# Newton steps for head norms and the head scaling, moved from GpSimd to VectorE in a three-part transformer kernel

## The chip, the cores and the metric

The kernel runs on one core of a Trainium2 chip. The metric is device time in microseconds of that core; three runs of the kernel before took 3611.74, 3617.32 and 3626.88 us, median 3617.32 us. Engines are written PE (TensorE), DVE (VectorE), ACT (ScalarE), POOL (GpSimd) and SP (SyncE, which issues the DMAs).

## The reference, cut to what matters

Two branches are added to x of shape (8, 512, 256), all in float32. The change lies in the second one, a hyperbolic ("Poincare ball") attention block. For each row, q, k and v are split into 16 heads of 16 values, and each head is scaled by a factor of its own norm:

```python
def logmap0(x):
    n = _norm(x)
    return jnp.arctanh(jnp.clip(n, EPS, MAX_TANH_ARG)) * x / n
def expmap0(v):
    n = _norm(v)
    return jnp.tanh(n) * v / n
def _to_heads(p):
    t = logmap0(p).reshape(B, S, H, HD) * (BETA_H / BETA_N)
    return expmap0(jnp.transpose(t, (0, 2, 1, 3)))
...
q = _to_heads(plin(xm, w_q, b_q))
k = _to_heads(plin(xm, w_k, b_k))
v = _to_heads(plin(xm, w_v, b_v))
...
scores = jnp.einsum('bhqd,bhkd->bhqk', qt, kt) / math.sqrt(HD)
...
out_h = expmap0(jnp.einsum('bhqk,bhkd->bhqd', attn, vt))
```

The kernel computes this as: square y (the projected q, k, v of 128 rows, 768 wide), sum each head's 16 squares (48 sums) and each of q, k, v's whole row (3 more), take 1/sqrt of these 51 numbers per row, limit them (`min`), and multiply the heads with the results.

## The kernel before, in words

Three parts follow one another: a mixture of experts with a memory attention (`moe_attention`), the ball block (`ball_parts`, `ball_block`), and two layers of windowed attention with a feed-forward (`window_layers`). Data is handled in tiles of 128 rows; the ball block has 32 of them, four to each of the eight sequences.

The order of all work in the ball block is written out by hand. There is a step counter G, and each engine has a function `step(G)` that issues what is due, in fixed order. `tile_due(G, k)` names the tile whose k-th step this is; a tile starts every fourth step. `at(G, n)` is the same for whole sequences, which start every 16 steps. So 16 steps are one sequence's period, in which four tiles of a later sequence are prepared, one sequence attends (16 score and value products, one per step) and an earlier one goes through its update and feed-forward. I write G=5 for "the step with G mod 16 = 5". The first steps (G below -1, with tiles 0 to 3 and the start of tile 4) are interleaved into the end of `moe_attention`; the rest runs in its own block.

One tile takes this way in the kernel before:

- k=1: PE projects q, k, v (L1878); DVE writes y from PSUM (`projected`, L1483 and L1486).
- k=2: ACT squares y (L1337). DVE sums (`ask_heads`, L1491 and L1492) and makes a first guess of 1/sqrt by integer arithmetic (L1033 and L1497). POOL then takes three Newton steps, 12 chained instructions on 128x51 numbers (`inverse_roots`, L1235 to L1238).
- k=4: DVE waits for POOL and limits the factors, four instructions (`limit_heads`, L1031, L1033, L1036, L1507). POOL then multiplies q and k (`scaled_heads`, L1252, into `zp`) and v (L1256, into `vals`).
- k=7: PE turns q and k (L1862), ACT and DVE copy them out (`queries` L1344, `keys` L1514).

POOL's other work in the block is the small power function on 128x4 numbers (`root`, L1219), asked for by DVE through `rins`, and the sum of the squares of the hidden layer (`squares_summed`, L1227 and L1230, tile `acc`), which DVE's `rows2` (L1646) and PE's `hidden_norms` (L1904) wait for. PE writes into three PSUM banks in turn, so each PE job waits until the engine that reads the third job before has freed the bank.

DVE's `step` runs, in this order: `take` (L1520), `limit_heads`, `divide` (L1535), then the updates of other sequences, `keys`, `rows` (L1463, L1465), `hidden` (L1671), `projected`, `ask_heads` and last `invert` (L1524, L1528). Instructions that depend on each other on DVE are chained over a semaphore (`Chain.link`).

Of the kernel before, what the change touches and what calls it, by code (L numbers as in the profile page):

```python
# [897 lines left out]
def ball_parts(nc, io, x1, xs, outer):  # L898
# [313 lines left out]
    def pool_steps(pool):  # L1212
        g = nc.gpsimd
        ch = Chain(pool, g_c, pooled[0])
# [17 lines left out]
        def inverse_roots(q):  # L1232
            pool.wait_ge(hn_ok, q + 1)
            for n in range(3):
                ch.link(g.tensor_tensor(hw[:], routh[:], routh[:], ALU.mult))  # L1235
                ch.link(g.tensor_tensor(hw[:], hw[:], rinh[:], ALU.mult))
                ch.link(g.tensor_scalar(hw[:], hw[:], 1.5, None, ALU.subtract))
                ins = g.tensor_tensor(routh[:], hw[:], routh[:], ALU.mult)  # L1238
                if n < 2:
                    ch.link(ins)  # L1240
            ins.then_inc(nw_ok, 1)

        def scaled_heads(q):
            f, t = divmod(q, NT)
            pool.wait_ge(hf_ok, q + 1)
            if q == 0:
                pool.wait_ge(clear_ok, 3)
            else:
                filled(pool, "zk", q - 1)
                if q == NT:  # L1250
                    pool.wait_ge(clear_ok, 5)
            g.tensor_tensor(zp[:, :, :, 0:DH].rearrange("p s h v -> p (s h) v"), y[:, 0:2 * D].rearrange("p (h v) -> p h v", v=DH),  # L1252
                            hf[:, 0:2 * NH].unsqueeze(2).broadcast_to([P, 2 * NH, DH]), ALU.mult).then_inc(z_ok, 1)
            if f >= 2:
                pool.wait_ge(pv_mm, (f - 1) * S)
            g.tensor_tensor(vals[f % 2][:, t, :, 0:DH], y[:, 2 * D:].rearrange("p (h v) -> p h v", v=DH),  # L1256
                            hf[:, 2 * NH:3 * NH].unsqueeze(2).broadcast_to([P, NH, DH]), ALU.mult).then_inc(z_ok, 1)

        def step(G):
# [6 lines left out]
            if tile_due(G, 4) is not None:  # L1266
                scaled_heads(tile_due(G, 4))
            if tile_due(G, 2) is not None:
                inverse_roots(tile_due(G, 2))
            pooled[0] = ch.base + ch.n  # L1270
# [1569 lines left out]
```

## Time and profile before

| | |
|---|---|
| median of the three runs | 3617.32 us |
| the profiled execution | 3617.32 us, its span 3615.5 us |
| PE busy | 3373.9 us, 93% of the span |
| DVE busy | 2133.1 us, 59% |
| ACT busy | 1697.8 us, 47% |
| POOL busy | 561.4 us, 16% |

The span is the time from the first to the last instruction. The ball block's own part lies between about 1220 and 2100 us; tiles 0 to 3 are prepared from about 1115 us on, and the last tile is done by about 1855 us. Outside 1115 to 1870 us the change touches nothing. A busy PE is the sign of a kernel bound by its matrix products; where PE is idle, the row behind names the instruction that it waited for.

### The profile page before, as it was taken

The page shows a single profiled execution, that of the slowest core. Times are in us where ns is not written, and L with a number is a line of the kernel's source. Part 1 is how long each engine was busy: PE and PEld are TensorE (multiplying, and loading weights), DVE is VectorE, ACT ScalarE, POOL GpSimd, SP SyncE. Part 2 cuts the span into 40 slices and gives each one's busy share as a digit, 9 for nine tenths or more (in the row PEclk, how much of TensorE's full clock was granted, in tenths as well). Part 3 has the DMA queues.
Part 4 walks back from the last instruction along what each step waited for, and adds up shares of the span by engine and source line. Part 5 has one row for each costly group of instructions (what it writes and reads, how often), then busy time and mean ns, then how long its engine had stood idle before and what let it go on. Part 6 is the DMA issues. An engine that isn't in the chain of part 4 may idle for free. (4 is left out here: it accounts for less than half of the span.)

```text
span 3615.5 us, 51727 instructions
## 1 busy us (share of the span) xinstructions
PE 3373.9 (93%) x18082; PEld 1905.3 (53%) x18082; DVE 2133.1 (59%) x6268; ACT 1697.8 (47%) x3271; POOL 561.4 (16%) x698
## 2 busy tenths in 40 slices
PE   8999999999996789999998658999999999999999
PEld 3455555555555434544444435555555555555554
DVE  3243333343346567777666558777777777777773
ACT  2233333333333466556555335555555555555552
POOL 0000000000002334344432211111111111111110
PEclk8999999999998899999999879999999999999999
DMA  4110110101100200000000030000000000000000
GB/s 178 54 62 30 39 54 30 58 33 35 56 10 16 78 8 8 16 7 16 13 11 12 14 133 18 21 21 21 21 21 21 21 27 27 27 27 27 19 22 20
DMA packets 77987, 120.48 MB, mean 33 GB/s; under 512 B 10224, under 2 KB 66315, under 8 KB 72608
## 3 DMA queue, kind: packets, MB, share of 16 engines
q1 hardware_dynamic: 77728, 117.17, 9.5%
q8 instruction: 146, 2.39, 0.3%
q14 instruction: 113, 0.93, 0.1%
HBM read 96.13 MB, written 16.83 MB: 31 GB/s over the span
## 5 line engine op out<-in xcount | busy, mean ns | idle before, releaser
L2637 PE MATMUL wps<-w_wqkv,w_hT 128*128 128x512 f32 x768 | 376.8, 615 | 3.1 <-DMA w_wo<-in_wwo 3.1
L2675 PE MATMUL wps<-w_xnT,w_w 128*128 128x512 f32 (+1 forms) x768 | 351.5, 598 | 24.6 <-DVE w_xnT L2500 20.4
L2259 POOL TENSOR_TENSOR w_rn<-w_n,w_mhalf 128x16 f32<-128x16 f32 x64 | 187.5, 2930 | 1095.8 <-DVE w_n L2437 1095.8
L1219 POOL TENSOR_TENSOR b_routs<-b_rins,b_expo 128x4 f32<-128x4 f32 x88 | 90.8, 1033 | 1495.4 <-DVE b_rins L1439 1495.4
L2287 ACT ACTIVATE w_pr<-w_sm,w_nmx,w_rn 128x256 f32<-128x256 f32 (+1 forms) x512 | 286.9, 564 | 10.0 <-DVE w_nmx L2418 9.4
L2675 PEld LDWEIGHTS wps<-w_xnT,w_w 128*128 128x128 f32 (+1 forms) x768 | 133.2, 178 | 217.4 <-issue 193.7
L656 PE MATMUL ps<-xT,b_late 128*128 128x512 f32 x512 | 245.8, 602 | 0.0
L672 PE MATMUL ps<-hid,b_late 128*128 128x512 f32 x512 | 240.8, 592 | 0.0
L2274 ACT ACTIVATE w_pT<-wps 128x512 f32<-128x512 f32 (+1 forms) x128 | 69.6, 544 | 328.8 <-PE wps L2584 328.8
L1284 ACT ACTIVATE bb_pr<-ps 128x1024 f32<-128x1024 f32 x128 | 130.4, 1019 | 175.9 <-PE ps L1814 175.5
L2637 PEld LDWEIGHTS wps<-w_wqkv,w_hT 128*128 128x128 f32 x768 | 137.4, 192 | 131.2 <-issue 126.1
L298 ACT ACTIVATE hid<-ps,rb 128x512 f32<-128x512 f32 x128 | 88.0, 687 | 222.8 <-PE ps L656 222.6
L2687 PE MATMUL wps<-w_w,w_h2T 128*128 128x256 f32 (+1 forms) x768 | 190.1, 392 | 1.8 <-issue 1.8
L2413 DVE CUSTOM_DVE_ANT_0 w_sm<-wps,w_wmask 128x256 f32<-128x256 f32 (+1 forms) x512 | 168.9, 386 | 33.8 <-issue 32.6
L2687 PEld LDWEIGHTS wps<-w_w,w_h2T 128*128 128x128 f32 (+1 forms) x768 | 137.4, 189 | 61.9 <-issue 48.6
L672 PEld LDWEIGHTS ps<-hid,b_late 128*128 128x128 f32 x512 | 97.1, 190 | 121.9 <-issue 121.5
L510 DVE TENSOR_REDUCE mx<-ps 128x8 f32<-128x512 f32 x32 | 22.1, 692 | 217.0 <-PE ps L753 217.0
L2296 ACT ACTIVATE w_qkr<-wps 128x512 f32<-128x512 f32 x128 | 76.5, 597 | 155.1 <-PE wps L2637 154.8
L1897 PE MATMUL ps<-bb_uT,bb_wf 128*128 128x512 f32 x256 | 123.3, 622 | 23.7 <-DVE bb_fT L1671 14.0
L2584 PEld LDWEIGHTS wps<-w_ident,w_pr 128*128 128x128 f32 x896 | 101.0, 141 | 77.3 <-issue 52.1
L407 DVE TENSOR_TENSOR hid<-hid,wm 128x512 f32<-128x512 f32 x128 | 88.3, 691 | 89.0 <-ACT hid L298 88.0
L2428 DVE TENSOR_SCALAR w_pr<-w_pr,w_ri 128x256 f32<-128x256 f32 (+1 forms) x512 | 137.6, 333 | 4.6
(330 smaller groups left out, 6766.3 us busy)
## 6 DMA issues: line engine op xcount, KB each, us to landing
b_late<-in_ew SPq DMA_DIRECT2D x32, 1024.0 KB, 6.8
w_xa<-xs SPq DMA_DIRECT2D x16, 512.0 KB, 3.9
w_xin<-xs SPq DMA_DIRECT2D x64, 128.0 KB, 3.8
xT<-in_xT SPq DMA_DIRECT2D x8, 512.0 KB, 3.7
xres<-in_x SPq DMA_DIRECT2D x32, 128.0 KB, 2.2
x<-x1t SPq DMA_DIRECT2D x32, 128.0 KB, 1.7
b_mod<-ada SPq DMA_DIRECT2D x16, 256.0 KB, 3.0
xs<-bb_wb SPq DMA_DIRECT2D x8, 512.0 KB, 2.8
```

Of the source, the lines that this page charges most:

```text
L656: ins = te.matmul(ps[:, G % 2], w1[:, k, j % M1 * P:(j % M1 + 1) * P], xT[:, b % 2, k], start=(k == 0), stop=(k == KD - 1))
L672: ins = te.matmul(ps[:, 2 + c], w2[:, j % M1, c * P:(c + 1) * P], hid[:, G % 4], start=(j == 0), stop=(j == J - 1))
L1284: a.activation(pr[:, G % 2, 0:2], ps[:, SC:SC + 2], ACT.Exp, scale=DH ** -0.5).then_inc(p_ok, 1)
L1897: ins = te.matmul(to, wf1[:, k, m * P:(m + 1) * P], uT2[:, k], start=(k == 0), stop=(k == KD - 1))
L2259: g.tensor_tensor(rn[:, i % 2, t], n2[:, n % 2, 1], mhalf[:], ALU.pow).then_inc(nr_ok, 1)
L2287: ins = a.activation(pr[:, j, lo:], sm[:, j, lo:], ACT.Exp, bias=nmx[:, G % 2, j:j + 1], scale=rn[:, i % 2, t, h:h + 1], accum_out=rs[:, G ...
L2413: ins = v.tensor_tensor_reduce(out=sm[:, j, lo:], in0=ps[:, g, c2 * 256 + lo:c2 * 256 + 256], in1=wmask[:, lo:], scale=1.0, scalar=-3.0e38 ...
L2428: ins = v.tensor_scalar(pr[:, j, lo:], pr[:, j, lo:], ri[:, G % 2, j:j + 1], None, ALU.mult)
L2584: ins = te.transpose(ps[:, 2 + g, (2 * c2 + k) * P:(2 * c2 + k + 1) * P], pr[:, j, k * P:(k + 1) * P], ident[:])
L2637: ins = te.matmul(to, hT[:, i % 2, k, t * P:(t + 1) * P], wqkv[:, i // B, k, s * 512:(s + 1) * 512], start=(k == 0), stop=(k == KD - 1))
L2675: ins = te.matmul(to[0:n], w1[:, i // B, k, lo:lo + n], xnT[:, k], start=(k == 0), stop=(k == KD - 1))
L2687: ins = te.matmul(to[:, a * D:(a + 1) * D], h2T[0:n, m, t * P:(t + 1) * P], w2[0:n, i // B, m], start=(m == 0), stop=(m == MH - 1))
```

## The change

POOL no longer takes part in the head factors. `inverse_roots` and `scaled_heads` are gone, with the buffer `hw` and four semaphores (`hf_ok`, `hn_ok`, `nw_ok`, `g_c`). The first guess and the three Newton steps now run on DVE in `ask_heads`, at k=2 as before; a Newton step has three instructions in place of four, the guess three in place of two. `limit_heads` moves from k=4 to k=5 and multiplies the heads itself, and the factor 1/R goes into the product for v.

```diff
-            if q:
-                dve.wait_ge(nw_ok, q)
-                dve.wait_ge(hf_ok, q)
-            s.ts(rinh[:], hn[:], EPS * EPS, 0.5, ALU.max, ALU.mult)
-            v.tensor_scalar(routh[:].bitcast(I32), rinh[:].bitcast(I32), -0.5, float(0x5F3759DF - (1 << 22)), ALU.mult, ALU.add).then_inc(hn_ok, 1)
+            s.ts(rinh[:], hn[:], EPS * EPS, None, ALU.max)
+            s.ts(routh[:].bitcast(I32), rinh[:].bitcast(I32), 1, None, ALU.arith_shift_right)
+            s.ts(routh[:].bitcast(I32), routh[:].bitcast(I32), -1.0, float(0x5F3759DF), ALU.mult, ALU.add)
+            for _ in range(3):
+                s.tt(hn[:], rinh[:], routh[:], ALU.mult)
+                ch.link(v.scalar_tensor_tensor(out=hn[:], in0=hn[:], scalar=-0.5, in1=routh[:], op0=ALU.mult, op1=ALU.mult))
+                ins = v.scalar_tensor_tensor(out=routh[:], in0=hn[:], scalar=1.5, in1=routh[:], op0=ALU.add, op1=ALU.mult)
+                ch.link(ins)
 
         def limit_heads(q):
-            dve.wait_ge(nw_ok, q + 1)
-            s.ts(routh[:], routh[:], -C, None, ALU.mult)
-            s.ts(routh[:, 3 * NH:], routh[:, 3 * NH:], 1.0, R, ALU.min, ALU.mult)
-            if q:
-                dve.wait_ge(z_ok, 2 * q)
...
+            f, t = divmod(q, NT)
+            s.ts(hf[:], routh[:], C, None, ALU.mult)
+            s.ts(hf[:, 3 * NH:], hf[:, 3 * NH:], 1.0, R, ALU.min, ALU.mult)
+            s.tt(hf[:, 0:3 * NH].rearrange("p (s h) -> p s h", s=3), hf[:, 0:3 * NH].rearrange("p (s h) -> p s h", s=3),
+                 hf[:, 3 * NH:].unsqueeze(2).broadcast_to([P, 3, NH]), ALU.min)
+            if q == 0:
+                dve.wait_ge(clear_ok, 3)
+            else:
+                if q == NT:
+                    dve.wait_ge(clear_ok, 5)
+                filled(dve, "zk", q - 1)
+            v.tensor_tensor(zp[:, :, :, 0:DH].rearrange("p s h v -> p (s h) v"), y[:, 0:2 * D].rearrange("p (h v) -> p h v", v=DH),
+                            hf[:, 0:2 * NH].unsqueeze(2).broadcast_to([P, 2 * NH, DH]), ALU.mult).then_inc(z_ok, 1)
+            if f >= 2:
+                dve.wait_ge(pv_mm, (f - 1) * S)
+            v.scalar_tensor_tensor(out=vals[f % 2][:, t, :, 0:DH], in0=y[:, 2 * D:].rearrange("p (h v) -> p h v", v=DH),
+                                   scalar=1.0 / R, in1=hf[:, 2 * NH:3 * NH].unsqueeze(2).broadcast_to([P, NH, DH]),
+                                   op0=ALU.mult, op1=ALU.mult).then_inc(z_ok, 1)
...
-            if tile_due(G, 4) is not None:
-                limit_heads(tile_due(G, 4))
+            if tile_due(G, 5) is not None:
+                limit_heads(tile_due(G, 5))
```

On DVE, at the end of step G=5 (tile 18), the kernel before has this between the head sums and `divide`, the multiply that writes `bb_oT`:

```order
L1491 TENSOR_REDUCE b_hn<-b_ysq 128x48
L1492 TENSOR_REDUCE b_hn<-b_hn 128x3
L1033 TENSOR_SCALAR b_rinh<-b_hn 128x51
L1497 TENSOR_SCALAR b_routh<-b_rinh 128x51
L1535 TENSOR_TENSOR bb_oT<-bb_raw,ps 128x512
```

At the same place of the changed kernel, with its own line numbers:

```order
L1457 TENSOR_REDUCE b_hn<-b_ysq 128x48
L1458 TENSOR_REDUCE b_hn<-b_hn 128x3
L1030 TENSOR_SCALAR b_rinh<-b_hn 128x51
L1030 TENSOR_SCALAR b_routh<-b_rinh 128x51
L1032 TENSOR_SCALAR b_routh<-b_routh 128x51
L1035 TENSOR_TENSOR b_hn<-b_rinh,b_routh 128x51
L1464 SCALAR_TENSOR_TENSOR b_hn<-b_hn,b_routh 128x51
L1465 SCALAR_TENSOR_TENSOR b_routh<-b_hn,b_routh 128x51
...
L1514 TENSOR_TENSOR bb_oT<-bb_raw,ps 128x512
```

The last three instructions ahead of the dots come three times, so ten instructions are added ahead of `divide`.

On DVE, from G=11 into G=12 (the factors of tile 19), the kernel before has `limit_heads` behind `keys` and nothing between `take` (`bb_raw`) and `rows2`:

```order
L1514 COPY b_late<-ps 128x4x128
L1031 TENSOR_SCALAR b_routh<-b_routh 128x51
L1033 TENSOR_SCALAR b_routh<-b_routh 128x3
L1036 TENSOR_TENSOR b_hf<-b_routh 128x48
L1507 TENSOR_SCALAR b_hf<-b_hf 128x16
...
L1671 TENSOR_SCALAR bb_fT<-ps,bb_bf 128x512 x2
L1520 COPY bb_raw<-ps 128x512
L1036 TENSOR_TENSOR b_cols<-b_cols,b_routs 128x4
L1031 TENSOR_SCALAR b_mod<-b_mod 128x256
L1646 SCALAR_TENSOR_TENSOR bb_fsq<-bb_xb,b_mv,b_mod 128x256
```

The changed kernel has there:

```order
L1650 TENSOR_SCALAR bb_fT<-ps,bb_bf 128x512 x2
L1499 COPY bb_raw<-ps 128x512
L1030 TENSOR_SCALAR b_hf<-b_routh 128x51
L1032 TENSOR_SCALAR b_hf<-b_hf 128x3
L1035 TENSOR_TENSOR b_hf<-b_hf 128x48
L1480 TENSOR_TENSOR b_late<-b_y,b_hf 128x32x16
L1484 SCALAR_TENSOR_TENSOR b_late<-b_y,b_hf 128x16x16
L1035 TENSOR_TENSOR b_cols<-b_cols,b_routs 128x4
L1030 TENSOR_SCALAR b_mod<-b_mod 128x256
L1625 SCALAR_TENSOR_TENSOR bb_fsq<-bb_xb,b_mv,b_mod 128x256
```

The limit has moved behind `take`, ahead of `rows2`, and the two head products have joined it (`b_late` is the buffer that holds `zp` and one of the two `vals`).

## Rows read from the trace of the kernel before

**Rows 1.** Windows: stretch, length, busy us (instructions) of each engine, PEclk, DMA.
```profile
1115.00:1240.00 125.00, 87.84 (x644) 58.29 (x642) 79.07 (x216) 41.79 (x66) 41.33 (x88) 0.81 0.18 61
1505.00:1560.00 55.00, 47.81 (x240) 22.14 (x239) 47.01 (x143) 33.43 (x60) 26.05 (x45) 0.94 0.07 20
1560.00:1608.00 48.00, 47.50 (x281) 27.94 (x280) 29.32 (x116) 28.08 (x61) 16.14 (x31) 1.00 0.02 6
1608.00:1711.00 103.00, 94.11 (x523) 48.69 (x522) 76.98 (x260) 63.16 (x123) 42.13 (x75) 1.00 0.05 14
```

**Rows 2.** Timeline of PE: start, us, line, form, [idle before <-releaser].
```profile
1519.00 1.14 PE L1814 MATMUL ps<-bb_qT,bb_kT 32*128 32x512 f32 x8 [1.71 <-ACT bb_pr L1285]
1528.70 3.70 PE L1897 MATMUL ps<-bb_uT,bb_wf 128*128 128x512 f32 x8 [1.23 <-DVE b_y L1483]
1542.13 1.98 PE L1897 MATMUL ps<-bb_uT,bb_wf 128*128 128x512 f32 x4 [1.07 <-DVE b_late L1514]
1554.11 1.30 PE L1904 MATMUL ps<-b_ones,bb_acc 128*128 128x1 f32 x8 [2.30 <-DVE b_y L1483]
```

**Rows 3.** Timeline of DVE, 1505 to 1565 us.
```profile
1506.62 0.75 DVE L1671 TENSOR_SCALAR bb_fT<-ps,bb_bf 128x512 f32<-128x512 f32 x1 [0.97 <-PE ps L1897]
1507.49 0.36 DVE L1036 TENSOR_TENSOR b_cols<-b_cols 128x4 f32<-128x4 f32 x2
1511.59 0.49 DVE L1036 TENSOR_TENSOR b_cols<-b_cols 128x4 f32<-128x4 f32 x2
1517.15 1.82 DVE L1036 TENSOR_TENSOR b_cols<-b_cols 128x4 f32<-128x4 f32 x3
1543.00 1.19 DVE L1036 TENSOR_TENSOR b_hf<-b_routh 128x48 f32<-128x48 f32 x1
1544.90 0.55 DVE L1036 TENSOR_TENSOR b_cols<-b_cols 128x4 f32<-128x4 f32 x3
1551.38 0.48 DVE L1646 SCALAR_TENSOR_TENSOR bb_fsq<-bb_xb,b_mv,b_mod 128x256 f32<-128x256 f32 x1 [2.64 <-POOL bb_acc L1230]
```

**Rows 4.** Groups by form, DVE, 1000 to 1880 us: count, busy us, mean ns, idle.
```profile
L1483 DVE SCALAR_TENSOR_TENSOR b_y<-ps,b_lim,b_bqkv 128x512 f32<-128x512 f32 x32 | 24.0, 748 | 24.4 <-PE ps L1878 22.9 <-POOL bb_val L1256 1.0 <-issue 0.3
L1031 DVE TENSOR_SCALAR b_routh<-b_routh 128x51 f32<-128x51 f32 x32 | 11.2, 350 | 21.6 <-POOL b_routh L1238 19.3 <-PEq L59 2.2
L1497 DVE TENSOR_SCALAR b_routh<-b_rinh 128x51 int32<-128x51 int32 x32 | 6.1, 190 | 1.1
L1507 DVE TENSOR_SCALAR b_hf<-b_hf 128x16 f32<-128x16 f32 x32 | 5.6, 175 | 1.1
```

**Rows 5.** Groups by form, DVE, 1240 to 1880 us.
```profile
L1535 DVE TENSOR_TENSOR bb_oT<-bb_raw,ps 128x512 f32<-128x512 f32 x27 | 18.4, 683 | 12.5 <-PE ps L1844 12.5
L1486 DVE SCALAR_TENSOR_TENSOR b_y<-ps,b_lim,b_bqkv 128x256 f32<-128x256 f32 x26 | 12.5, 479 | 0.3
```

**Rows 6.** Timeline of POOL at the end of that stretch, and earlier.
```profile
1517.32 1.06 POOL L1252 TENSOR_TENSOR b_late<-b_y,b_hf 128x512 f32<-128x512 f32 x1 [1.12 <-DVE b_hf L1507]
...
1546.95 1.06 POOL L1252 TENSOR_TENSOR b_late<-b_y,b_hf 128x512 f32<-128x512 f32 x1
1547.96 0.62 POOL L1256 TENSOR_TENSOR b_late<-b_y,b_hf 128x256 f32<-128x256 f32 x1
1548.54 2.73 POOL L1230 TENSOR_TENSOR bb_acc<-bb_acc,bb_fsq 128x512 f32<-128x512 f32 x2
```

**Rows 7.** Timeline of DVE and PE in other places.
```profile
1152.40 1.09 PE L741 MATMUL ps<-b_ident,ktok 128*128 128x128 f32 x4 [7.25 <-DVE att L566]
1411.28 0.56 DVE L1031 TENSOR_SCALAR b_routh<-b_routh 128x51 f32<-128x51 f32 x1 [2.17 <-POOL b_routh L1238]
1574.37 0.69 DVE L1520 COPY bb_raw<-ps 128x512 f32<-128x512 f32 x1 [5.56 <-issue]
1585.90 0.69 DVE L1535 TENSOR_TENSOR bb_oT<-bb_raw,ps 128x512 f32<-128x512 f32 x1 [0.55 <-PE ps L1844]
1588.79 3.62 PE L1853 MATMUL ps<-bb_wo,bb_oT 128*128 128x256 f32 x16
1592.82 0.21 DVE L1036 TENSOR_TENSOR b_hf<-b_routh 128x48 f32<-128x48 f32 x1
```

More of the change, by code:

```diff
@@ L935, in ball_parts @@
     hf = keep("hf", [P, HW])
-    hw = keep("hw", [P, HW])
     rinh = keep("rinh", [P, HW])
@@ L964, in ball_parts @@
     s_mm, p_ok, pv_mm, raw_ok = sem("s_mm"), sem("p_ok"), sem("pv_mm"), sem("raw_ok")
-    rcp_ok, w_ok, hf_ok, hn_ok, nw_ok, g_c = (sem(n) for n in ("rcp_ok", "w_ok", "hf_ok", "hn_ok", "nw_ok", "g_c"))
+    rcp_ok, w_ok = sem("rcp_ok"), sem("w_ok")
     th1_ask, th1_ok, th2_ask, th2_ok = sem("th1_ask"), sem("th1_ok"), sem("th2_ask"), sem("th2_ok")
@@ L975, in ball_parts @@
     FX, FW = cols[:, 20], cols[:, 21]
-    chained, pooled, asks, turn = [0], [0], [0], [0]
+    chained, asks, turn = [0], [0], [0]
     def X(c):
@@ L1213, in pool_steps @@
         g = nc.gpsimd
-        ch = Chain(pool, g_c, pooled[0])
         def root(kind, n):
@@ L1230, in squares_summed @@
                 g.tensor_tensor(acc[:], acc[:], fsq[:, m % 2], ALU.add).then_inc(acc_ok, 1)
[L1232 to L1257, printed above, removed]
         def step(G):
@@ L1265, in step @@
                 root(*asked)
-            if tile_due(G, 4) is not None:
[L1267 to L1270, printed above, removed]
             if among(G, F1):
@@ L1492, in ask_heads @@
             ch.link(v.tensor_reduce(hn[:, 3 * NH:], hn[:, 0:3 * NH].rearrange("p (s h) -> p s h", s=3), AX.X, ALU.add))
-            if q:
-                dve.wait_ge(nw_ok, q)
-                dve.wait_ge(hf_ok, q)
-            s.ts(rinh[:], hn[:], EPS * EPS, 0.5, ALU.max, ALU.mult)
-            v.tensor_scalar(routh[:].bitcast(I32), rinh[:].bitcast(I32), -0.5, float(0x5F3759DF - (1 << 22)), ALU.mult, ALU.add).then_inc(hn_ok, 1)
-        def limit_heads(q):
-            dve.wait_ge(nw_ok, q + 1)
-            s.ts(routh[:], routh[:], -C, None, ALU.mult)
-            s.ts(routh[:, 3 * NH:], routh[:, 3 * NH:], 1.0, R, ALU.min, ALU.mult)
-            if q:
-                dve.wait_ge(z_ok, 2 * q)
-            s.tt(hf[:, 0:3 * NH].rearrange("p (s h) -> p s h", s=3), routh[:, 0:3 * NH].rearrange("p (s h) -> p s h", s=3),
-                 routh[:, 3 * NH:].unsqueeze(2).broadcast_to([P, 3, NH]), ALU.min)
-            v.tensor_scalar(hf[:, 2 * NH:3 * NH], hf[:, 2 * NH:3 * NH], 1.0 / R, None, ALU.mult).then_inc(hf_ok, 1)
+            s.ts(rinh[:], hn[:], EPS * EPS, None, ALU.max)
@@ L1710, in step @@
                 take(group_due(G, 0))
-            if tile_due(G, 4) is not None:
-                limit_heads(tile_due(G, 4))
+            if tile_due(G, 5) is not None:
+                limit_heads(tile_due(G, 5))
             if group_due(G, 2) is not None:
```

## The prediction, on record before the changed kernel ran

> **What bounds the kernel now.** I read the page first (PE busy 93%, DVE 59%, POOL 16%): PE bounds the kernel as a whole, so more DVE work costs only where PE waits for DVE. The windows show where that is. One period of 16 steps, 1608 to 1711 us, has PE busy 94.11 of 103 us, and the period before it splits into two halves [rows 1]: from 1505 to 1560 us PE is idle for 7.2 us and DVE busy for 47.01 of 55; from 1560 to 1608 us PE is busy for 47.50 of 48 and DVE for 29.32. The reader is to see a heavy half, in which DVE sets the pace (G=5 to 12), and a light half, in which PE does. The timelines confirm it: DVE waits for PE last at 1506.62 and then has no wait until 1551.38, where it waits 2.64 us for POOL's `acc` [rows 3], and in between PE stops four times, for 1.71, 1.23, 1.07 and 2.30 us, each time for DVE or for ACT, which itself was held by DVE's `rows` [rows 2]. So a microsecond added to DVE in the heavy half is a microsecond of the end time, and one added in the light half is nearly free. The pattern comes six times with tile work in it (starting near 1323, 1401, 1505, 1608, 1711 and 1813 us). The third place is the overlap with the first part, 1115 to 1240 us: PE busy 87.84 of 125 and DVE 79.07, with PE once 7.25 us behind DVE [rows 1, 7]; neither is full, they wait for each other in turn.
>
> **The price of a tile.** The trace has no `scalar_tensor_tensor` of 51 numbers. It has a `tensor_scalar` of 51 at 0.19 us [rows 4], a `tensor_tensor` of 48 at 0.21 [rows 7], and `scalar_tensor_tensor` of 512 and 256 at 0.748 and 0.479 [rows 4, 5]: 1.05 ns for each number, so 0.479 - 205 x 0.00105 = 0.26 us at 51. Bounds 0.21 and 0.48; I take 0.26. A link of the chain adds 0.03 to 0.04. One Newton step is 0.25 + 2 x 0.30 = 0.85 us, three are 2.55, the additional shift is 0.22: `ask_heads` grows by 2.8 us (2.5 at the low bound, 4.1 at the high one). In `limit_heads` four instructions went, about 0.22 + 0.20 + 0.25 + 0.18 = 0.85 us without a disturbance; now there are three (0.67), a product of 512 (0.683, by L1535) and one of 256 (0.479, by L1486), about 1.75 with the overlap of the two ends [rows 4, 5]. Per tile DVE gets 2.8 + 0.9 = 3.7 us more, for 32 tiles 118 us. POOL loses the 12 Newton instructions and 1.06 + 0.62 us of products [rows 6], none of which is on the path except as said below.
>
> **What DVE gets back.** First, waits: in `limit_heads` it waited 19.3 us in total for POOL's Newton steps, in ten places [rows 4]; most of these lie in the start-up and the light halves, but two, of 2.16 and 2.17 us, lie in the first and second heavy stretch (the second in [rows 7]). Second, collisions: three chained instructions on 128x4 numbers take 0.55 us, but 1.82 us at 1517.15, just when POOL's product L1252 and then L1256 run [rows 3, 6]: 1.27 us lost. The same pair, two instructions, takes 0.36 us alone and 0.49 beside POOL's Newton steps [rows 3]; some twelve such small losses make 0.9 us in the heavy stretch. Those 2.2 us come back. A `tensor_tensor` of 48 that takes 0.21 alone takes 1.19 at 1543.00 [rows 3]; that is beside POOL's `acc` sums, which stay, so I count this loss as moved and not as gone.
>
> The Trainium skill, in "SBUF — State Buffer", section "Who interferes with whom", says that a DVE instruction with two SBUF inputs and a GpSimd instruction that reads SBUF exclude each other for a whole instruction. By that rule the new Newton instructions and head products on DVE (all with two SBUF inputs) and POOL's `acc` sums would now block each other in turn, up to 1.3 us for each `acc` instruction that meets them; the rows at 1517.15 and 1543.00 agree with it.
>
> **The sum of a heavy stretch**, G=5 to 12: two `ask_heads` (G=5, 9), +5.6; two `limit_heads` gone (G=7, 11), -1.7; one `limit_heads` with products (G=8), +1.7; collisions gone, -2.2. That is +3.4 us. The second `limit_heads` with products (G=12) I cost at nothing: it stands between `take` and `rows2`, where DVE waits 2.64 us for `acc`, which starts at 1548.54 only after POOL's two products and would now start up to 1.68 us earlier [rows 3, 6]. Its 1.75 us and a collision with `acc` fill that hole and no more. If the hole were gone, it would cost 1.75 to 3 us. In the first two stretches the 2.2 us wait for POOL also goes: +1.2 each. Together 4 x 3.4 + 2 x 1.2 = 16 us. Bounds: with the high price of the small instructions 6 x 6 = 36; if PE's and ACT's own chain hid half, 8.
>
> **The light half.** `take` has 5.56 us of idle time ahead of it, so DVE enters G=0 and G=4 with nothing pending [rows 7], and `limit_heads` behind it delays `projected` by about 1 us, for which PE has other work. `ask_heads` at G=1 ends some 2.8 us later and pushes `divide`, which starts at 1585.90 after 0.55 us of idle, to about 1588.6 to 1589.3; PE starts L1853, which needs it, at 1588.79 without a wait [rows 7]. So PE waits about 0.7 us, in six periods 4 us; bounds 0 and 12. At G=13 the same push falls into DVE's slack behind `rows2`.
>
> **The overlap, 1115 to 1240 us.** Five `ask_heads` and four `limit_heads` are added, 17.4 us, less some 5 us of collisions: 12 us. DVE is busy there for 63% of the time [rows 1]; I take half, 6 us. Bounds 0 and 12. In the start-up behind it, POOL's Newton latency goes from a path that PE hardly waits on: 0.
>
> Sum: 16 + 4 + 6 = **+26 us**. The profiled execution took 3617.32 us (span 3615.5 and 1.8 us around it), which is also the median, so the forecast is 3643 us, slower by 0.7%.
>
> **The rivals.**
> 1. *It hides.* PE's idle time in the heavy half may not be DVE's throughput but a few single waits, of which the new order lengthens only one or two, and `rows2` may start earlier than I think because `acc` does. For it: PE is 93% busy, and ACT has waits in the same places. Against it: DVE has no wait in 45 us. Then +1 us per period and 3 to 6 elsewhere: 3617 + 10 = 3627 us.
> 2. *Faster.* The exclusion between DVE and POOL and the round trips decide. At `rows2` `acc` could be 1.7 us earlier; the 2.2 us of collisions and, in two stretches, 2.2 us of waiting go too. Place: the end of each heavy stretch, where PE waits 2.30 us on L1904. It decides if the added Newton instructions fall where DVE was blocked anyway, that is if DVE's added busy time per heavy stretch stays below 2.2 + 1.7 us. Then 6 x -1.7 - 2 x 2.2 - 5 (overlap) = -20, so 3597 us. Against it: the additions sum to 5.6 us of chained instructions in a stretch without a gap.
> The Trainium skill has the rule for this rival in the section named above; by it alone the collisions fall, but `acc` stays as a partner in them.
> 3. *DVE bounds everything.* If the collisions between `acc` and the new instructions come on top and the light half has less slack than it shows: 118 - 28 (collisions) - 19.3 (waits) = +70, 3687 us. Against it: DVE is busy for only 29.32 of 48 us in the light half [rows 1]. Beside it, PEclk is 0.94 in 1505 to 1560 and 0.81 in the overlap, where PE is less busy, against 1.00 later [rows 1]; a less busy PE could lose clock in more places and add some us of its own.
>
> **How the numbers follow.** About half a per cent, 18 us, is what a measurement can tell from no change. Forecast (3630 to 3660 us) 0.5; it hides (3617 to 3634) 0.28; faster 0.09; DVE bounds (over 3660) 0.13. A part of the forecast's low end is under 3635 and counts as no change. So slower by over 0.5%: 0.60, within: 0.31, faster: 0.09. The range takes in most of the hiding case and the lower part of the last: 3612 to 3668 us; the likeliest case alone is 3630 to 3660.
>
> **What would show it.** In the changed profile: `scalar_tensor_tensor` of 51 at 0.26 us, `ask_heads` 2.8 us longer; the period near 1608 us some 4 us longer than 103; PE's waits on ACT L1285's and `keys`' counterparts longer by 2 to 3 us in the heavy half; `rows2` with no wait for `acc`; the 1.27 us collision beside the old product gone, and one of about 1.2 us within the Newton steps or the head products. The prediction is wrong if the period stays at 103 us or shrinks, if `rows2` still waits for `acc`, or if the light half grows by more than 2 us.

## The result, and the profile after

The changed kernel took 3677.34 us (median of four runs, 3676.51 to 3678.23); the kernel before, on the same chip, 3617.83 us (four runs, 3611.74 to 3626.88). The ratio is 1.0163, 95% interval 1.0146 to 1.0179: slower by 59.5 us where 26 were forecast. The direction was right, the size was not. The profiled execution took 3681.4 us.

The first lines of the page of the kernel after (busy us, share of the span, instructions):

```profile
span 3679.6 us, 51595 instructions
PE 3405.7 (93%) x18082; PEld 1915.6 (52%) x18082; DVE 2207.2 (60%) x6620; ACT 1698.4 (46%) x3271; POOL 383.3 (10%) x250
```

The span grew by 64.1 us, but PE's share stayed at 93%: its 18082 matmuls took 3405.7 us in place of 3373.9. Of the 64.1 us 32.3 are idle time of PE and 31.8 are the same matmuls taking longer. Not all of that is the change's: behind the last copy into `bb_raw`, where both kernels do the same work, the same 7580 matmuls took 6.0 us longer in this execution. The stretch behind it, before and then after (length, busy us (instructions) of PE, PEld, DVE, ACT, POOL, then PEclk and DMA):

```profile
1957.91:3615.50 1657.59, 1539.77 (x7580) 922.93 (x7580) 1128.61 (x3521) 834.67 (x1864) 242.27 (x110) 0.98 0.09 28
2017.43:3679.60 1662.17, 1545.79 (x7580) 926.06 (x7580) 1128.66 (x3521) 834.06 (x1864) 241.97 (x110) 0.97 0.09 28
```

Up to there the kernel after is 59.5 us behind, 33.7 of them idle time of PE and 25.9 longer matmuls. My sum knew only the first kind.

To place the loss I compare the start of `take` (the copy into `bb_raw`, 32 of them, numbered from 0) in both traces. The first starts 13.4 us later than before, the ninth (number 8) 38.0, the 16th 42.3, the 24th 54.2, the last 59.5 us later. So there are three parts: 13.4 us are lost in the overlap with the first part of the kernel; 24.6 us in the start-up, from the first to the ninth `take`, where the first two sequences attend and no earlier sequence has a feed-forward; 21.5 us in all the rest.

Windows of the kernel before over the start-up (stretch, length, busy us (instructions) of PE, PEld, DVE, ACT, POOL, then PEclk and DMA):

```profile
1242.00:1292.00 50.00, 45.41 (x290) 18.45 (x286) 23.70 (x61) 29.33 (x41) 18.57 (x44) 0.94 0.02 6
1292.00:1353.00 61.00, 50.54 (x318) 23.45 (x314) 44.58 (x173) 39.48 (x68) 22.28 (x48) 0.97 0.03 8
1353.00:1392.00 39.00, 36.56 (x224) 18.79 (x220) 27.87 (x93) 26.69 (x46) 15.63 (x33) 0.95 0.03 8
```

The same stretches of the kernel after, cut at the same `take`s (numbers 0, 3, 6 and 8):

```profile
1256.00:1314.00 58.00, 48.42 (x286) 19.29 (x278) 30.82 (x90) 29.33 (x41) 1.96 (x2) 0.85 0.02 5
1314.00:1384.00 70.00, 55.53 (x322) 25.97 (x322) 52.07 (x208) 39.69 (x68) 6.25 (x7) 0.89 0.02 7
1384.00:1430.00 46.00, 39.31 (x224) 20.02 (x220) 30.65 (x112) 26.54 (x46) 3.79 (x4) 0.89 0.02 7
```

The start-up took 150 us before and 174 after. PE's idle time in it went from 17.5 to 30.7 us and its busy time from 132.5 to 143.3, at a clock of 0.85 to 0.89 where it had 0.94 to 0.97. DVE is busy for no more than 65% (113.5 of 174 us), and yet that is where the kernel loses most.

A later period, cut at `take` 12, 14 and 16, before:

```profile
1496.00:1547.00 51.00, 45.61 (x230) 18.45 (x223) 44.55 (x145) 31.56 (x58) 21.94 (x39) 0.97 0.06 19
1547.00:1599.00 52.00, 49.70 (x291) 31.69 (x289) 31.49 (x115) 30.73 (x64) 20.25 (x37) 0.97 0.03 9
```

and after, with the overlap behind it, which was 125 us long in [rows 1]:

```profile
1534.00:1591.00 57.00, 48.45 (x228) 19.12 (x228) 49.64 (x168) 32.36 (x59) 13.92 (x13) 0.88 0.06 17
1591.00:1642.00 51.00, 49.96 (x300) 30.85 (x292) 36.92 (x136) 30.04 (x63) 6.59 (x7) 1.00 0.03 9
1115.00:1253.00 138.00, 90.51 (x642) 58.97 (x640) 89.61 (x277) 41.46 (x66) 6.14 (x6) 0.77 0.16 55
```

By the `take`s this heavy half grows by 4.8 us and the light half behind it by -0.4 (the windows are cut at whole us, so each can be a us off). PE loses in the heavy half both by idle time and by longer matmuls. The overlap grows by 13.4 us, of which 10.6 are idle time of PE. All four later periods together, `take` 12 to 28, before and after:

```profile
1496.00:1900.00 404.00, 371.84 (x2054) 192.93 (x2047) 282.38 (x923) 238.86 (x464) 152.77 (x267) 0.98 0.04 13
1534.00:1960.00 426.00, 386.90 (x2062) 197.39 (x2058) 317.30 (x1083) 239.94 (x464) 77.12 (x71) 0.94 0.04 12
```

Cut exactly at the `take`s, the four periods grow by 20.9 us: PE's idle time by 6.9 (32.2 to 39.1) and the time of the same 2054 matmuls by 14.0 (372.4 to 386.4), at a clock of 0.94 in place of 0.98.

PE's waits in the start-up (what waited, for whom: us in total, times, longest). Kernel before, 1242 to 1392 us:

```profile
PE ps L1814 <- ACT bb_pr L1285: 14.8, 14, 3.2
PE ps L1853 <- DVE bb_oT L1535: 1.5, 2, 0.9
```

Kernel after, the same work, 1256 to 1430 us:

```profile
PE ps L1793 <- ACT bb_pr L1251: 15.8, 11, 3.9
PE ps L1832 <- DVE bb_oT L1514: 6.7, 2, 3.5
PE ps L1848 <- DVE bb_oT L1514: 5.4, 4, 1.4
PE ps L1793 <- DVE bb_kT L1493: 3.1, 1, 3.1
```

The waits for ACT are about as long as before in total, 1.0 us more. What is new are those for `divide` (`bb_oT`) and `keys` (`bb_kT`), which stand behind the Newton steps in DVE's queue. One such place in the timelines of the kernel after (start, us, engine, line, form, [idle before <-releaser]), DVE first:

```profile
1324.09 0.95 DVE L1457 TENSOR_REDUCE b_hn<-b_ysq 128x48 f32<-128x768 f32 x1 [1.53 <-ACT b_ysq L1303]
1325.99 0.21 DVE L1035 TENSOR_TENSOR b_hn<-b_rinh,b_routh 128x51 f32<-128x51 f32 x1
...
1327.96 0.21 DVE L1465 SCALAR_TENSOR_TENSOR b_routh<-b_hn,b_routh 128x51 f32<-128x51 f32 x1
1328.20 0.69 DVE L1514 TENSOR_TENSOR bb_oT<-bb_raw,ps 128x512 f32<-128x512 f32 x1
...
1329.04 5.33 PE L1832 MATMUL ps<-bb_wo,bb_oT 128*128 128x256 f32 x16 [3.49 <-DVE bb_oT L1514]
...
1336.64 3.62 PE L1832 MATMUL ps<-bb_wo,bb_oT 128*128 128x256 f32 x16
```

The same product in the kernel before:

```profile
1303.04 3.69 PE L1853 MATMUL ps<-bb_wo,bb_oT 128*128 128x256 f32 x16 [0.92 <-DVE bb_oT L1535]
```

`divide` waits behind the head sums, which wait for ACT's squares, and now behind nine Newton instructions as well (2.2 us, 1325.99 to 1328.20). PE stands for 3.49 us in place of 0.92, and then its 16 matmuls take 5.33 us in place of 3.69; the same 16 take 3.62 at 1336.64, after work without a gap. The second loss comes with the first: the clock granted between 1329 and 1335 us is 0.72, and between 1276 and 1281 us, behind a stop of 2.39 us, 0.50, which is the lower of the two levels (1.2 of 2.4 GHz). The windows, and PE's row at 1276:

```profile
1276.00:1281.00 5.00, 5.00 (x12) 1.95 (x13) 1.58 (x4) 2.94 (x7) 0.00 (x0) 0.50 0.22 52
1329.00:1335.00 6.00, 5.96 (x24) 4.31 (x24) 4.04 (x19) 0.20 (x1) 0.00 (x0) 0.72 0.01 1
...
1276.00 2.09 PE L1793 MATMUL ps<-b_late 32*128 32x512 f32 x8 [2.39 <-ACT bb_pr L1251]
```

The second way goes over ACT. In the kernel after `rows` (L1431) came late, and ACT's queue, with the exponentials in it, stood behind it. The same place, before and then after:

```profile
1328.30 0.42 ACT L1293 ACTIVATE b_junk<-b_late 128x256 f32<-128x256 f32 x1 [1.55 <-DVE b_late L1465]
1330.78 1.14 PE L1814 MATMUL ps<-bb_qT,bb_kT 32*128 32x512 f32 x8 [1.96 <-ACT bb_pr L1285]
```

```profile
1357.93 0.48 DVE L1431 SCALAR_TENSOR_TENSOR b_late<-b_late,b_cols,b_mod 128x256 f32<-128x256 f32 x1
1358.45 0.42 ACT L1259 ACTIVATE b_junk<-b_late 128x256 f32<-128x256 f32 x1 [4.03 <-DVE b_late L1431]
1360.93 2.09 PE L1793 MATMUL ps<-bb_qT,bb_kT 32*128 32x512 f32 x8 [3.09 <-ACT bb_pr L1251]
```

PE waits 3.09 us in place of 1.96, and its eight score matmuls take 2.09 us in place of 1.14.

### The profile page after: what moved, and what is told of

Same layout as the page of the kernel before. It is cut to its first block and busy times, and to the rows that moved or that the text cites. A ratio compares the mean times of both kernels' runs of the same rounds, so it can differ in the third digit from the quotient of the medians.

```text
span 3679.6 us, 51595 instructions
## 1 busy us (share of the span) xinstructions
PE 3405.7 (93%) x18082; PEld 1915.6 (52%) x18082; DVE 2207.2 (60%) x6620; ACT 1698.4 (46%) x3271; POOL 383.3 (10%) x250
## 3 DMA queue, kind: packets, MB, share of 16 engines
q8 instruction: 146, 2.39, 0.3%
## 5 line engine op out<-in xcount | busy, mean ns | idle before, releaser
L2654 PE MATMUL wps<-w_xnT,w_w 128*128 128x512 f32 (+1 forms) x768 | 352.5, 599 | 24.5 <-DVE w_xnT L2479 20.3
L1876 PE MATMUL ps<-bb_uT,bb_wf 128*128 128x512 f32 x256 | 139.1, 689 | 31.8 <-DVE bb_fT L1650 14.4
```

What stands on the lines that cost most here:

```text
L1876: ins = te.matmul(to, wf1[:, k, m * P:(m + 1) * P], uT2[:, k], start=(k == 0), stop=(k == KD - 1))
L2654: ins = te.matmul(to[0:n], w1[:, i // B, k, lo:lo + n], xnT[:, k], start=(k == 0), stop=(k == KD - 1))
```

## The experiments

The theory after the first look: *place*. The nine Newton instructions stand at the end of step k=2, ahead of the next step's `divide`, the small values for ACT, `keys` and `rows`. What they push is the loss. Its rival: *load*, any 3.3 us per tile more on DVE costs this much, wherever it stands. Two more rivals were the head products and the later place of the limit, and POOL's share in the collisions. All ratios are against the kernel before on the same chip. The table at the end of this section has the shifts of `take` for all of them.

**Which half of the change is it? `e1_newton_pool`** gives the Newton steps back to POOL (DVE makes the guess in its old form of two instructions) and keeps the limit and the head products on DVE:

```diff
-            for _ in range(3):
-                s.tt(hn[:], rinh[:], routh[:], ALU.mult)
...
+            v.tensor_scalar(routh[:].bitcast(I32), rinh[:].bitcast(I32), -0.5, float(0x5F3759DF - (1 << 22)), ALU.mult, ALU.add).then_inc(hn_ok, 1)
...
         def limit_heads(q):
+            dve.wait_ge(nw_ok, q + 1)
```

> Half of the change: the Newton steps stay on POOL at k=2, the limit and the two products move to DVE at k=5. Theory A (the loss of the changed kernel, +59.5 us, comes from the Newton instructions, because they stand in DVE's queue ahead of divide and keys): within 10 us of before, 3608 to 3628 us, and the 1.27 us collision beside the product is gone. Theory B (DVE's total work counts, wherever it stands): the products and limits are a quarter of the added 3.7 us per tile, so +15 us, 3633 us. Theory C (moving the limit from k=4 to k=5 is what costs, since DVE's products now stand behind take): +40 us or more.

Measured: 3615.06 us, ratio 0.9983 (0.9974 to 0.9993).

**`e2_products_pool`** is the other half: Newton steps on DVE, `limit_heads` at k=4 and both products on POOL.

```diff
-            if tile_due(G, 5) is not None:
-                limit_heads(tile_due(G, 5))
+            if tile_due(G, 4) is not None:
+                limit_heads(tile_due(G, 4))
...
+            g.tensor_tensor(zp[:, :, :, 0:DH].rearrange("p s h v -> p (s h) v"), y[:, 0:2 * D].rearrange("p (h v) -> p h v", v=DH),
```

> The other half: Newton on DVE in ask_heads, the limit at k=4 and the two products on POOL as before. Theory A: nearly the whole loss, +45 to +60 us, 3663 to 3678 us. Theory B: three quarters of it, +45 us. Theory C: under +15 us.

Measured: 3677.41 us, 1.0156 (1.0139 to 1.0173). The Newton half carries the whole loss; the products on DVE, with some 1.1 us per tile, cost nothing measurable, and neither does the limit's move to k=5.

**Place or load? `e3_newton_late`** runs the same instructions, the nine of the Newton steps one step later, as the last work of DVE's step k=3, where `divide` and `keys` are not behind them.

```diff
             s.ts(routh[:].bitcast(I32), routh[:].bitcast(I32), -1.0, float(0x5F3759DF), ALU.mult, ALU.add)
+
+        def newton_heads(q):
             for _ in range(3):
...
                 ask_heads(tile_due(G, 2))
+            if tile_due(G, 3) is not None:
+                newton_heads(tile_due(G, 3))
```

> The changed kernel with the same instructions, only the nine Newton instructions stand one step later: at the end of DVE's step k=3 (behind divide and keys) instead of k=2. Theory A: the waits of PE for divide and keys in the start-up go (1.3 to 3.5 us each), so at least 25 of the 59.5 us come back: 3630 to 3652 us. Theory B: nothing changes, 3670 to 3680 us, since DVE has the same work. A clock that falls with PE's idle time (granted 0.85 to 0.89 in the start-up of the changed kernel against 0.94 to 0.97 before) would follow the idle time and rise again.

Measured: 3644.28 us, 1.0066 (1.0049 to 1.0082), 33 us less than the changed kernel with the same instructions. Its windows over the start-up, cut at the same `take`s:

```profile
1256.00:1304.00 48.00, 43.43 (x278) 18.21 (x274) 30.82 (x92) 28.59 (x40) 2.01 (x2) 0.95 0.03 6
1304.00:1368.00 64.00, 54.66 (x326) 25.33 (x325) 51.81 (x208) 42.03 (x72) 6.40 (x7) 0.94 0.03 7
1368.00:1406.00 38.00, 35.12 (x223) 18.11 (x225) 30.32 (x112) 25.08 (x45) 3.63 (x4) 0.97 0.02 8
```

and its longest wait of PE for `divide` in the same stretch, 1256 to 1406 us:

```profile
PE ps L1836 <- DVE bb_oT L1516: 2.2, 2, 1.3
```

The start-up is back at 150 us though DVE is as busy in it as in the changed kernel (112.95 against 113.54 us), the clock is back at 0.94 to 0.97, and the waits for `divide` fell from 12.1 us (6.7 and 5.4) to 2.2. In the start-up, then, this much load costs nothing and its place everything. The profiled run of `e3_newton_late`, 3657.52 us, was 13.2 above the median, so the start-up's 24.7 us are shown, and where the other 8 or so of the 33 came from is not.

**`e4_before_load`** adds load to the kernel before: ten chained instructions on 51 numbers, their results unused, at the end of `ask_heads`; POOL keeps all its work.

```diff
+            s.ts(dum[:, 0], hn[:], 1.0, None, ALU.max)
+            for _ in range(3):
+                s.tt(dum[:, 1], dum[:, 0], dum[:, 0], ALU.min)
+                ch.link(v.scalar_tensor_tensor(out=dum[:, 1], in0=dum[:, 1], scalar=1.0, in1=dum[:, 0], op0=ALU.min, op1=ALU.min))
+                ch.link(v.scalar_tensor_tensor(out=dum[:, 0], in0=dum[:, 1], scalar=1.0, in1=dum[:, 0], op0=ALU.min, op1=ALU.min))
```

> The kernel before, with ten additional chained DVE instructions on 51 numbers at the end of ask_heads, whose result nothing uses: DVE gets the load of the Newton steps at the same place, and POOL keeps all its work. It is the price without the return. Theory A: at least as slow as the changed kernel, 3680 to 3700 us, since the collisions with POOL (2.2 us in each heavy stretch, 13 us in six) and the waits for POOL are not given back. If the removal of POOL's work gave nothing back, it equals e2, about 3670 us.

Measured: 3694.99 us, 1.021 (1.0193 to 1.0228). The loss is there again, with POOL's part as before, and it is 17.6 us more than `e2_products_pool`, where POOL no longer does Newton steps. From `take` 12 to the last 34.2 us are lost in the one and 20.3 in the other, 3.5 us for each of the four later periods. But the added instructions run just beside POOL's Newton steps here, which in no other kernel of this case happens, and they are longer than the real ones for it (busy us, mean ns | idle):

```profile
L1502 DVE SCALAR_TENSOR_TENSOR b_dum<-b_dum 128x51 f32<-128x51 f32 x96 | 26.9, 280 | 3.3
```

With 278 and 266 ns for the other two forms, the nine take 2.47 us per tile where the real ones take 1.91 (212 ns each). So 0.57 us per tile, or 2.3 of the 3.5 us of a period, is a loss that this run made itself. What the relief of POOL returns is not shown by it; some 1.2 us per period are left.

**`e5_newton_mid`** puts the nine instructions into step k=3 too, but right behind `divide`, ahead of the small updates, `keys` and `rows`.

```diff
                 divide(group_due(G, 2))
+            if tile_due(G, 3) is not None:
+                newton_heads(tile_due(G, 3))
```

> The changed kernel with the nine Newton instructions at k=3 between divide and the other work, ahead of keys (in e3_newton_late they stood behind both). If the wait of PE for divide alone carries the start-up loss, this equals e3, 3640 to 3650 us. If keys, which free a PSUM bank and feed the scores, carries a good part of it, it lies in between, 3652 to 3668 us.

Measured: 3677.2 us, 1.0153 (1.0136 to 1.017), no better than the changed kernel and slower than either case that I expected. The waits for `divide` are as short as in `e3_newton_late` (2.2 us), but those for ACT's exponentials (12.0 us there) and `keys` (0.8) grew. In the start-up, 1253 to 1420 us:

```profile
PE ps L1797 <- ACT bb_pr L1251: 20.6, 12, 4.6
PE ps L1797 <- DVE bb_kT L1495: 3.0, 1, 3.0
```

So `divide` alone isn't the point.

**`e12_newton_keys`**, run last, has them directly behind `keys`, still ahead of `rows`:

```diff
                 keys(tile_due(G, 7))
+            if tile_due(G, 3) is not None:
+                newton_heads(tile_due(G, 3))
```

> The changed kernel with the nine Newton instructions at k=3 directly behind keys (in e5 they stood ahead of the small updates and of keys, in e3 behind rows and hidden, at the end of the step). If what stands between divide and keys carries the loss that e5 kept (keys itself and the small values that ACT waits for ahead of its exponentials): near e3, 3640 to 3655 us. If rows, behind it, carries it (ACT squares its result before the next exponentials): near e5, 3665 to 3680 us.

Measured: 3654.24 us, 1.0095 (1.0078 to 1.0111). Between `divide` and the end of `keys` stand 23 us (3677.2 to 3654.24), behind `keys`, in `rows` and the rest, 10 (to 3644.28).

**`e8_all_late`** moves the head sums and the guess along to the end of k=3:

```diff
-            if tile_due(G, 2) is not None:
-                ask_heads(tile_due(G, 2))
             if tile_due(G, 3) is not None:
-                newton_heads(tile_due(G, 3))
+                ask_heads(tile_due(G, 3))
```

> The changed kernel with all of ask_heads (sums, guess and Newton steps) at the end of DVE's step k=3. Theory A: 1.4 us more are taken from the place ahead of divide than in e3, so it is as fast as e3 or faster, 3625 to 3645 us. DVE's total work is that of the changed kernel, so theory B says 3677 us. What stays over before is the overlap with the first part and the heavy stretches, where DVE has no gap.

Measured: 3647.28 us, 1.0079 (1.0062 to 1.0096), no gain over `e3_newton_late` and 2 us above what I expected: the sums, 1.2 us, did not stand in the way of anything more.

**How does the loss grow? `e7_one_step`** is the changed kernel with one Newton step in place of three; two refinements are left out.

```diff
-            for _ in range(3):
+            for _ in range(1):
```

> The changed kernel with one Newton step instead of three (the factors are less exact; two refinements of 1/sqrt are left out): six chained instructions less, 1.5 us per tile by their measured 0.21 us and link. If each microsecond ahead of divide costs the same, the loss falls by 1.5 of 2.3 us, to about 20 us: 3640 us. If there is a slack of 0.5 to 1 us ahead of divide, and only what is beyond it costs, it falls to under 10 us: 3620 to 3630 us.

Measured: 3629.61 us, 1.0027 (1.0018 to 1.0037). Six of nine instructions, 1.5 us per tile, carry 48 us (3677.34 to 3629.61), about as much as 32 tiles x 1.5 us. With the clock's share in it that is a loss of about one for one in the mean; the first step, the additional shift, the limit and the products together cost the 9.5 us that remain against the kernel before on its chip. So the loss is not even: of the two cases expected, the one with some slack ahead of `divide` came out.

**Is the low clock a loss of its own? `e9_fill`** puts six matmuls of 512 columns in front of the product that waits for `divide`, in the first two sequences (the trace shows each as two, 12 in all).

```diff
         def project(b, p):
-            emptied(pe, "bc", b * G4 + G4 - 1)
             to, ready = claim(f"wo{p}", b)
+            if b < 2 and p == 0:
+                for _ in range(6):
+                    te.matmul(to, ident[:], wo[:, 0:2].rearrange("p g d -> p (g d)"), start=True, stop=True)
+            emptied(pe, "bc", b * G4 + G4 - 1)
```

> The changed kernel with six matmuls of 128x512 more on PE ahead of its wait for divide, in the first project job of the first two sequences (at 1329.04 and 1418.27 of the changed kernel PE was idle there for 3.49 and 3.16 us and its 16 matmuls then took 5.33 and 5.09 us, against 3.62 for the same 16 a little later). Their result is overwritten by the real ones. If the lower clock follows PE's idle time: the 16 matmuls take 3.6 to 3.7 us at both places, and the kernel is some 3 us faster although PE does 2.7 us more at each. If the clock falls for another reason, they still take over 5 us.

Measured: 3688.99 us, 1.0194 (1.0178 to 1.0209), by the ratios 11 us slower than the changed kernel where 3 us faster was expected. The test missed its design: PE's wait lay in the bank's claim, which `divide` frees, so the fillers stood behind the stop and not in it.

```profile
1327.66 7.11 PE L1830 MATMUL ps<-bb_wo,b_ident 128*128 128x512 f32 x12 [3.39 <-DVE bb_oT L1514]
1334.61 3.62 PE L1835 MATMUL ps<-bb_wo,bb_oT 128*128 128x256 f32 x16
```

It still shows something: what comes first after the idle time is what runs slowly. The clock granted between 1327 and 1334 us, under the fillers, is 0.76, and from 1334 to 1339 us 1.00; the product behind them takes 3.62 us in place of 5.33. It doesn't show what the kernel would take with a busy PE; a filler that runs in the stop was not tried.

**Is there a better order?** With the Newton steps on POOL, **`e6_sums_late`** moves `ask_heads` and POOL's steps to k=3, at the end:

```diff
-            if tile_due(G, 2) is not None:
-                inverse_roots(tile_due(G, 2))
+            if tile_due(G, 3) is not None:
+                inverse_roots(tile_due(G, 3))
...
-            if tile_due(G, 2) is not None:
-                ask_heads(tile_due(G, 2))
+            if tile_due(G, 3) is not None:
+                ask_heads(tile_due(G, 3))
```

> e1 (Newton on POOL, products on DVE) with the head sums and the first guess at the end of DVE's step k=3 instead of k=2, so that nothing of the head work stands ahead of divide and keys, and DVE doesn't wait there for ACT's squares either. Theory A (place in the queue decides): faster than before, 3590 to 3612 us. If before had enough slack at this place: equal to e1, 3612 to 3620 us. If the head sums come so late that POOL's result is late for the limit at k=5: slower than e1.

Measured: 3627.57 us, 1.002 (1.001 to 1.0029), slower than `e1_newton_pool`. POOL then gets its work so late that `limit_heads` waits for it (22.2 us in 13 places, against 1.5 us in 2), and `invert` behind it on DVE. The longest new wait of PE in the start-up:

```profile
PE ps L1836 <- DVE bb_rcx L1520: 7.7, 3, 4.7
```

**`e10_limit_late`** is `e1_newton_pool` with `limit_heads` directly ahead of `projected`:

```diff
-            if tile_due(G, 5) is not None:
-                limit_heads(tile_due(G, 5))
             if group_due(G, 2) is not None:
...
+            if tile_due(G, 5) is not None:
+                limit_heads(tile_due(G, 5))
             if tile_due(G, 1) is not None:
```

> e1 (Newton on POOL, products on DVE) with limit_heads still in step k=5, but directly ahead of projected instead of directly behind take, so that in the heavy stretch result, rows and rows2 come before it. If the place ahead of these costs in e1: 3600 to 3612 us. If it is hidden in e1 (rows2 waits for acc anyway): the same, 3612 to 3620 us.

Measured: 3621.56 us, 1.001 (1.0001 to 1.0019), by the ratios some 10 us worse than `e1_newton_pool` and outside both cases expected: behind `rows` and `rows2`, the limit and the products cost.

**`e11_sums_next`** takes `ask_heads` out of the end of k=2 and puts it directly behind `divide` in k=3, so that `divide` no longer stands behind the head sums and POOL gets its work early enough:

```diff
                 divide(group_due(G, 2))
+            if tile_due(G, 3) is not None:
+                ask_heads(tile_due(G, 3))
```

> e1 with ask_heads directly behind divide at k=3 (in e6 it stood at the end of that step and POOL was late for k=5). divide then doesn't wait for ACT's squares and the head sums, 1.4 us and more; the rest of step k=3 comes as late as in e1, and POOL's result is 1 to 2 us later than in e1. If divide's place carries: 3600 to 3612 us. If only what stands behind divide counts (keys, rows, the values that ACT waits for), as e5 says: no change against e1, 3612 to 3620 us.

Measured: **3602.27 us**, 0.9948 (0.9934 to 0.9962), 17 us below the kernel before and the fastest of all. DVE and PE at the place shown above:

```profile
1294.93 0.68 DVE L1527 TENSOR_TENSOR bb_oT<-bb_raw,ps 128x512 f32<-128x512 f32 x1
1296.42 0.95 DVE L1473 TENSOR_REDUCE b_hn<-b_ysq 128x48 f32<-128x768 f32 x1 [0.81 <-ACT b_ysq L1319]
...
1297.71 3.62 PE L1845 MATMUL ps<-bb_wo,bb_oT 128*128 128x256 f32 x16
```

`divide` runs first, DVE then waits 0.81 us for ACT's squares where nothing that PE needs at once is behind it, and PE starts without a stop.

By the shifts of `take` against the kernel before, in us, in each kernel's profiled run: overlap is the shift of number 0, start-up that of number 8 less that of 0, the rest that of the last less that of 8. Each line is one execution, and a few us of difference say nothing. That of `e3_newton_late` is 13.2 us above its median (by the medians its loss is 23.5 us), so its overlap and rest together are about 13 us too high.

| kernel | overlap | start-up | rest | sum |
|---|---|---|---|---|
| my forecast | 6 | 2 | 18 | 26 |
| after | 13.4 | 24.6 | 21.5 | 59.5 |
| e2_products_pool | 14.2 | 23.9 | 21.9 | 59.9 |
| e4_before_load | 14.5 | 24.5 | 37.6 | 76.7 |
| e9_fill | 12.1 | 35.0 | 18.1 | 65.2 |
| e5_newton_mid | 10.2 | 17.5 | 31.6 | 59.3 |
| e12_newton_keys | 6.4 | 7.3 | 21.2 | 34.9 |
| e3_newton_late | 13.8 | -0.1 | 23.2 | 36.9 |
| e8_all_late | 9.5 | -4.6 | 23.0 | 28.0 |
| e7_one_step | 0.5 | 9.1 | -2.5 | 7.1 |
| e1_newton_pool | -1.1 | -2.7 | -0.2 | -3.9 |
| e6_sums_late | -1.3 | -1.0 | 9.6 | 7.2 |
| e10_limit_late | -1.0 | -2.5 | 6.9 | 3.4 |
| e11_sums_next | -5.0 | -5.5 | -8.3 | -18.7 |

The table splits the cause. The start-up column falls from 24.6 to about 0 with the place of the nine instructions and DVE's work unchanged: that part is place. The rest column stays at 21 to 23 us for four of the five places (31.6 ahead of `keys` is the fifth; the 23.2 of `e3_newton_late` is not firm) and is near zero with POOL doing the steps or with a third of them. That is how load would look: none of the five places got rid of it. The waits say the same. In the changed kernel PE waits for `divide` in the later periods too (1534 to 1960 us),

```profile
PE ps L1848 <- DVE bb_oT L1514: 13.6, 7, 2.8
```

and in `e8_all_late` that wait is gone, but the one for `hidden` (`bb_fT`) is 11.3 us there, and PE's idle time over the same four periods is 38.5 us, hardly less than the 39.1 of the changed kernel.

## Why the prediction was off, by its own steps

- **Start-up: the step that failed.** I put 0 for the start-up in the sum, with 1.2 us in each of the first two heavy stretches, of which the first lies in it, and 0.7 in a light half: 2 us. It was 24.6. I had asked there only whether PE waits for POOL's Newton latency, which it hardly does, and not what stands behind the additional instructions on DVE. I then gave the first two stretches a *smaller* price than the others, as the wait for POOL was going. By the trace a third of DVE's time was free there, and a low share says nothing of slack at one place in the queue. `e3_newton_late` shows it: the same instructions cost 24.6 us there in one place and nothing in the other. Slack is where the next engine doesn't wait for the queue behind.
- **The later periods.** From `take` 12 on, four periods: forecast 4 x (3.4 + 0.7) = 16.4 us, measured 20.9 (4.4, 6.0, 5.8 and 4.7). The stretch from 8 to 12, forecast at 1.9, gave 0.6. The mis-sized term is the heavy stretch, 3.4 against 4.8, 4.4, 4.2 and 3.1 by the `take`s. And that although its first part was smaller than I had it: a `scalar_tensor_tensor` of 51 takes 0.212 us, my lower bound and not the 0.26 I took, so `ask_heads` grew by 2.4 us and not 2.8. What I had left out of the sum is the clock (0.88 in place of 0.97 in the first of these heavy stretches). It is the larger part: of the 20.9 us only 6.9 are idle time of PE, which is all that my 16.4 stood for, and 14.0 are slower matmuls. That the two sums lie near each other is in part luck. How much of the 14.0 is the Newton steps' own isn't settled: in `e1_newton_pool` the same matmuls took 8.3 us longer than before, with 3.0 us less idle time. The light halves gave -0.4 and three times 1.6, where I had 0.7, and over 2 would have been a sign against me. One sign failed: I expected longer waits of PE for ACT in the heavy half, and over the four periods they fell from 8.5 to 1.6 us; the wait for `divide` came in their place.
- **The overlap.** Forecast 6 (bounds 0 and 12), measured 13.4, above my upper bound. "I take half" had no row behind it: DVE's busy time up to the first `take` grew by 11.1 us (80.9 to 92.0), and the stretch grew by more than that. `e7_one_step` has 0.5 there, so two of the three Newton steps carry nearly all of it. The stretch doesn't tell place from load: the shift is 13.4 and 13.8 for two places and 6.4 for a third, and what decides between them stays open.
- **Collisions and `acc`.** This mechanism was right, and its size too. `rows2` has no wait for `acc` any more, and a collision of the limit with `acc` took the place of the one with the products:

```profile
1589.99 2.69 POOL L1228 TENSOR_TENSOR bb_acc<-bb_acc,bb_fsq 128x512 f32<-128x512 f32 x2 [0.50 <-ACT bb_fsq L1323]
...
1591.53 1.18 DVE L1032 TENSOR_SCALAR b_hf<-b_hf 128x3 f32<-128x3 f32 x1
1594.46 0.48 DVE L1625 SCALAR_TENSOR_TENSOR bb_fsq<-bb_xb,b_mv,b_mod 128x256 f32<-128x256 f32 x1
```

  Three numbers per row take 1.18 us beside POOL's sum, against 0.19 for 51 alone. By what DVE's instructions took over those of the same form undisturbed, added up from 1000 to 1960 us, the collisions fell from 57 to 30 us; in the four later periods they fell from 31 to 23, 2.0 us for each where I had put 2.2. Groups by form, DVE (busy us, mean ns | idle), of the kernel before and then after:

```profile
L1704 DVE SCALAR_TENSOR_TENSOR bb_wb<-b_xa,b_cols,bb_wb 128x256 f32<-128x256 f32 x8 | 6.7, 892 | 0.0
```

```profile
L1683 DVE SCALAR_TENSOR_TENSOR bb_wb<-b_xa,b_cols,bb_wb 128x256 f32<-128x256 f32 x8 | 3.3, 479 | 0.0
L1480 DVE TENSOR_TENSOR b_late<-b_y,b_hf 128x512 f32<-128x512 f32 x32 | 22.1, 692 | 1.1
L1464 DVE SCALAR_TENSOR_TENSOR b_hn<-b_hn,b_routh 128x51 f32<-128x51 f32 x96 | 20.3, 212 | 3.3
```

  So one collision with `acc` that I had not counted is gone (892 to 479 ns), as the limit and the products now stand there in its place, and the head product has the 0.69 us of the sum. It was no lack of relief, then, that made the forecast too low. The Trainium skill, "SBUF — State Buffer", section "Who interferes with whom", has the exclusion of DVE and GpSimd; the rows with 892 and 479 ns agree with it. As the prediction says of this rule, `acc` stayed as a partner in the collisions.
- **The rivals.** Rival 3 came nearest in time, 3687 us, by a mechanism that isn't the one: DVE doesn't bound everything, as `e3_newton_late` with the same DVE work is 33 us faster, and the products on DVE are free. What I wrote beside it, that a less busy PE could lose clock and "add some us of its own", was no side remark but up to 25.9 of the 59.5 us. Rival 1 had it right for the start-up that a few single waits count there, and had their price far too low. Rival 2 did not come. `e1_newton_pool` and `e11_sums_next` are slightly faster than before, but they changed the order too, and whether fewer collisions have a part in it was not tested.

## What to carry to other kernels

Price an instruction added to an in-order queue by what stands behind it and who waits for that, and not by how busy its engine is; the same nine instructions cost 33 us more or less by one place in the order. Where TensorE is made to stop (here for 2.4 to 3.5 us; after 1.96 us nothing was lost at one place), add the low clock after it to the wait: compare its busy time, not only its idle time, at an equal count of matmuls. And when a chain of small dependent instructions with slack behind it sits on an idle engine, price leaving it there and moving only the few large ones: `e1_newton_pool` is as fast as before or slightly faster, the full move 1.6% slower.
